# Eight weight buffers and a new order of issue for the first experts of a two-layer transformer, with the first attention reordered ahead of them

## The chip, the cores and the metric

The kernel runs on one core of a Trainium2 chip. A core has five engines that run side by side, each with its own program: TensorE (matrix products), VectorE, ScalarE, GpSimd, and SyncE, which does no arithmetic and issues most transfers between the chip's large memory and the on-chip memory. The engines wait for each other and for transfers by semaphores. In the profile they are PE (with PEld for the loading of a weight tile), DVE, ACT, POOL and SP. The metric is the time of one execution on the device in microseconds; the median of 3 runs of the kernel before is 986.25 us (985.23 to 989.34).

## The reference

The input is 32 sequences of 256 tokens with 128 features, 8192 tokens in all. Two layers follow, each a normalisation, an attention without softmax and a mixture of experts, all from the same normalised rows and added to the input:

```
xn = layernorm(x)
x = x + L0_attn(xn) + L0_ffn(xn)
xn = layernorm(x)
x = x + L1_attn(xn) + L1_ffn(xn)
```

The first attention is linear: q = elu(xn Wq + bq) + 1 and k likewise, 16 heads of 8, kv = sum of k v over a sequence, out = (q kv) Wo. The first feed-forward part has two halves. A shared expert, silu(xn swg) * (xn swu) swd, is computed for every token. Then there are 8 experts with 176 inner features; a softmax of xn gate_w picks two for each token, and the result is the sum of their silu(xn wg) * (xn wu) wd, weighted by the two scores over their sum. The second layer has a causal attention with 8 heads and again 8 experts, top two, with 512 inner features and gelu.

## The kernel before

The tokens stand in 16 groups of 512. The program has four stages that follow each other: the first attention with the shared expert (0 to 252 us of the span), the first experts (252 to 463), the second attention (463 to 715) and the second experts (715 to 988). The order of the work is written out by hand for each engine, in the functions `sync_program`, `tensor_program`, `vector_program`, `scalar_program` and `pool_program`; the tables at the head of the file (`STATS`, `COLUMNS`, `LOGITS`, `ROUTE`, `SENDS`, and `EX_...` for the experts' stage) say in which step, or beside which tile, the small work of the routing and of the next layer stands.

**First attention.** The loop runs over steps 2 to 18; step s works on group s-2 (queries, keys, values, the shared expert) and finishes group s-3 (state, mixing, output). Beside it, one or two later groups are prepared: VectorE makes their statistics (L1058 to L1063), GpSimd the reciprocal deviations `rstd` (L1848), VectorE the shifts, ScalarE the normalised rows `a_rows` (`normalise`, L1550), TensorE transposes these (L568), and ScalarE copies the columns out (L1555). The logits of the gate are multiplied by TensorE and copied by ScalarE (L1568). VectorE chooses the experts, in pieces that the letters of `ROUTE` name: the last ones, "i", "k" and "l" (L1149 to L1191), work out where each expert's rows begin and which expert each tile has; the table of tiles is spread by TensorE (L605) and written in "j" (L1196 to L1198). In each step ScalarE first works on the queries (`queries0`, L1583), which wait for TensorE, and the normalised rows come behind them. GpSimd sends each token's rows to its two experts' places in the buffer `sent` by indirect transfers of 128 rows (L1854), 128 in all, distributed over the steps by `SENDS`.

**First experts.** The rows sent lie in 36 tiles; a tile is two halves of 256 slots, each with an expert of its own. SyncE works through the tiles in order. For tile n it waits until TensorE has transposed tile n-4 (there are four buffers), reads the places of the two halves from a table (L492) and loads the rows (L544, two transfers); waits for the results of tile n-4; stores them to `outs` (L499, two transfers); reads the two experts' numbers (L492) and loads their weights (L555, two transfers) into one of `NSTAGE` = 4 buffers `ex_stage`. TensorE transposes tile n+1 (`rows_to_columns`, L771), multiplies tile n by the gate and up weights (`product`, L778 to L780), and multiplies the hidden features of tile n-1 by the down weights (`down0`, L809). Each of the first products is made of three, from a rounded high part and a low part of rows and of weights: ScalarE makes the high parts (`split_weights`, L1668; `split_rows`, L1674) and VectorE the low parts (L1334, L1340). ScalarE also makes silu (L1683), VectorE the hidden features (L1367), and ScalarE copies the results of tile n-2 out (`results0`, L1701):

```
for n in range(NTILES + 1):
    if n >= 2:
        results0(n - 2)
    if n + 1 < NTILES:
        split_weights(0, n + 1)
        split_rows(0, n + 1, 6)
    if n < NTILES:
        silu(n, 0)
        silu(n, 1)
```

GpSimd gathers results back for the tokens (L1865) when enough tiles are stored, and from tile 11 on VectorE and the other engines also begin the next layer (sums, statistics, columns, logits).

## Time and profile before

| what | value |
|---|---|
| median of 3 runs | 986.25 us |
| the profiled execution | 989.72 us |
| its span | 988.1 us |
| PE busy over the span | 854.7 us (86%) |
| DVE busy | 693.6 us (70%) |
| ACT busy | 568.8 us (58%) |
| POOL busy | 625.4 us (63%) |
| first experts, 252 to 463 us, PE busy | 174.92 us |

All durations come from one profiled execution. "Busy" leaves out register and semaphore instructions and the issue of transfers, so an engine that waits for nothing may still be shown idle. "Idle before" names what ended a wait last. A share over the whole span is a mean over the four stages; what one stage could gain is read in that stage. PEclk is the clock granted to TensorE, as a share of full speed.

### The profile page before, as it was taken

Reading aid. Unit: us, or ns where it says so; the run is one execution under the profiler, and the core shown is the slowest. Engines: PE = TensorE matmul, PEld = TensorE weight load, DVE = VectorE, ACT = ScalarE, POOL = GpSimd, SP = SyncE. Lnnn points to the kernel's source line nnn. Section 1 sums busy time; section 2 is a strip of 40 time slices with the busy share of each in tenths; the row PEclk is TensorE's granted clock in tenths of the full one; section 3 lists DMA queues with packets and bytes.
Section 4 is the critical chain, followed back from the end, with each engine's and each line's share of the span. In section 5 each row is a group of like instructions: output and inputs, shape, how many; then the busy total and the mean of one; then the engine's idle time right before and its main releaser. Section 6 shows DMA issues by size and latency. Waiting matters only on the chain.

```text
span 988.1 us, 22328 instructions
## 1 busy us (share of the span) xinstructions
PE 854.7 (86%) x7923; PEld 761.4 (77%) x7923; DVE 693.6 (70%) x1800; ACT 568.8 (58%) x1184; POOL 625.4 (63%) x607
## 2 busy tenths in 40 slices
PE   5789999989698887887799889887799799999992
PEld 4678788879698887886466666555699799999992
DVE  6878877866455887665578878878754566667774
ACT  4755654444355556554787677465375566766561
POOL 2256767757005647455688877776777777757664
PEclk9999999999799999999899999899899999999997
DMA  9699981121578888764111111111866588799995
GB/s 279 190 408 395 396 309 49 49 83 52 168 230 257 259 256 247 217 190 149 35 39 40 37 36 41 40 35 41 299 193 221 184 284 265 253 311 333 358 330 160
DMA packets 130510, 190.67 MB, mean 193 GB/s; under 512 B 15872, under 2 KB 85504, under 8 KB 130272
## 3 DMA queue, kind: packets, MB, share of 16 engines
q1 hardware_dynamic: 95520, 139.90, 41.9%
q0 software_dynamic: 16832, 34.77, 10.9%
q10 hardware_dynamic: 18048, 14.58, 4.8%
q8 instruction: 64, 1.05, 0.4%
q14 instruction: 46, 0.38, 0.1%
HBM read 110.47 MB, written 80.84 MB: 194 GB/s over the span
## 4 chain that ended last, share of the span: by engine, by line
PE 50%; DVE 12%; SPq 9%; ACT 9%; issue 8%; DMA 7%; POOL 4%; DVEq 0%; ACTq 0%; POOLq 0%
PE pair L832 9%; DMA ex_stage<-in_experts 4%; ACT a_rows L1550 4%; PE pair L699 3%; PE pair L779 3%; PE pair L778 3%; PE pair L780 3%; PE pair L926 3%; POOL back L1951 3%; SPq L492 3%; SPq L544 2%; SPq L499 2%; PE pair L619 2%; PE pair L949 2%; SPq L555 2%
## 5 line engine op out<-in xcount | busy, mean ns | idle before, releaser
L1854 POOL DMA_INDIRECT sent<-a_rows,slot x224 | 221.8, 990 | 98.7 <-issue 51.7
L1865 POOL DMA_INDIRECT ex_joined<-outs,slot x128 | 132.3, 1034 | 115.2 <-PE pair L771 81.5
L1951 POOL DMA_INDIRECT back<-ex_tile_out,address x142 | 155.4, 1095 | 64.7 <-issue 33.6
L1668 ACT ACTIVATE ex_w_hi<-ex_stage 128x768 fp32r<-128x768 f32 (+1 forms) x72 | 67.9, 943 | 154.5 <-DMA ex_stage<-in_experts 153.9
L778 PE MATMUL pair<-ex_x_hi,ex_w_hi 128*128 128x256 f32 x497 | 148.4, 299 | 0.0
L779 PE MATMUL pair<-ex_x_lo,ex_w_hi 128*128 128x256 f32 x497 | 142.3, 286 | 0.0
L780 PE MATMUL pair<-ex_x_hi,ex_w_lo 128*128 128x256 f32 x497 | 142.2, 286 | 0.0
L1334 DVE TENSOR_TENSOR ex_w_lo<-ex_stage,ex_w_hi 128x768 fp32r<-128x768 f32 (+1 forms) x72 | 77.7, 1079 | 88.7 <-ACT ex_w_hi L1668 88.2
L832 PE MATMUL pair<-ex_stage,ex_hid 128*128 128x128 f32 x1136 | 132.5, 275 | 0.0
L832 PEld LDWEIGHTS pair<-ex_stage,ex_hid 128*128 128x128 f32 x1136 | 129.9, 192 | 0.0
L1693 ACT ACTIVATE ex_hid<-pair,ex_stage 128x256 f32<-128x256 f32 x284 | 107.1, 498 | 0.1
L778 PEld LDWEIGHTS pair<-ex_x_hi,ex_w_hi 128*128 128x128 f32 x497 | 96.6, 194 | 0.2 <-ACT ex_hid L1693 0.2
L779 PEld LDWEIGHTS pair<-ex_x_lo,ex_w_hi 128*128 128x128 f32 x497 | 96.6, 194 | 0.0
L780 PEld LDWEIGHTS pair<-ex_x_hi,ex_w_lo 128*128 128x128 f32 x497 | 96.5, 194 | 0.0
L809 PE MATMUL pair<-ex_stage,ex_hid 128*128 128x128 f32 x568 | 73.1, 284 | 8.2 <-DVE ex_hid L1367 7.5
L809 PEld LDWEIGHTS pair<-ex_stage,ex_hid 128*128 128x128 f32 x568 | 69.4, 199 | 9.2 <-issue 8.3
L1848 POOL TENSOR_TENSOR rstd<-variance,minus_half 128x4 f32<-128x4 f32 (+1 forms) x26 | 32.4, 1247 | 54.4 <-DVE variance L1063 54.2
L771 PE MATMUL pair<-consts,ex_tile_in 128*128 128x128 f32 x250 | 40.6, 286 | 26.0 <-DVE ex_x_lo L1340 20.2
L1583 ACT ACTIVATE a_qe<-pair,bq0neg 128x512 f32<-128x512 f32 x16 | 11.0, 688 | 78.0 <-PE pair L621 78.0
L771 PEld LDWEIGHTS pair<-consts,ex_tile_in 128*128 128x128 f32 x250 | 29.3, 146 | 31.1 <-DVE ex_x_lo L1340 28.3
L619 PE MATMUL pair<-a_xT_hi,a_w_hi 128*128 128x512 f32 x112 | 49.7, 444 | 2.4 <-DVE a_xT_lo L1250 2.0
L1367 DVE TENSOR_TENSOR ex_hid<-ex_gate_s,pair 128x512 f32<-128x512 f32 (+1 forms) x72 | 48.7, 677 | 3.8 <-ACT ex_gate_s L1683 2.8
(239 smaller groups left out, 2046.2 us busy)
## 6 DMA issues: line engine op xcount, KB each, us to landing
ex_stage<-in_experts SPq DMA_DIRECT2D x72, 578.0 KB, 5.4
outs<-v_heads SPq DMA_DIRECT2D x8, 4352.0 KB, 33.8
ex_stage<-in_experts SPq DMA_DIRECT2D x72, 320.0 KB, 3.4
ex_tile_in<-sent SPq DMA_DIRECT2D x72, 128.0 KB
outs<-ex_tile_out SPq DMA_DIRECT2D x71, 128.0 KB, 2.4
ex_joined<-back ACTq DMA_DIRECT2D x16, 512.0 KB, 8.2
ex_tile_in<-sent SPq DMA_DIRECT2D x54, 132.0 KB
X<-in_x SPq DMA_DIRECT2D x16, 256.0 KB, 5.5
```

The source lines that it names most:

```text
L619: pe.matmul(o, w0_hi[:, c:c + P], hi, start=True, stop=False)
L771: m = pe.transpose(bank[b][:, s * P:(s + 1) * P], tile_in[i // NTILES][i % NIN][:, s, 0:C], ident)
L778: pe.matmul(o[:, of_half], wh, x_hi[i % 2][:, of_half], start=True, stop=False)
L779: pe.matmul(o[:, of_half], wh, x_lo[i % 2][:, of_half], start=False, stop=False)
L780: m = pe.matmul(o[:, of_half], wl, x_hi[i % 2][:, of_half], start=False, stop=True)
L809: m = pe.matmul(bank[7][:, i * C:(i + 1) * C], hid[n % 2][c][:, i * P:(i + 1) * P], stage[0][n % NSTAGE][:, i // HALF, 2 * F0P + c * C:2 * ...
L832: m = pe.matmul(bank[b][:, s * C:(s + 1) * C], hid[n % 2][c][:, s * P:(s + 1) * P], stage[1][i % NSTAGE][:, s // HALF, F1 + c * C:F1 + (c ...
L1334: dve.tensor_tensor(w_lo[layer][i % NSTAGE][:, 0:k, 0:u], stage[layer][i % NSTAGE][:, 0:k, 0:u], w_hi[i % 2][:, 0:k, 0:u].bitcast(F32), AL ...
L1693: m = act.activation(hid[n % 2][c][:, of_half], bank[c][:, of_half], ACT.Gelu, bias=stage[1][i % NSTAGE][:, h, b1:b1 + 1])
L1854: pool.indirect_dma_start(out=sent[layer], out_offset=bass.IndirectOffsetOnAxis(ap=slot_i[layer][k][:, s, j:j + 1], axis=0), in_=rows[laye ...
L1865: pool.indirect_dma_start(out=joined[g % NJOIN][:, j, k, :], out_offset=None, in_=outs, in_offset=bass.IndirectOffsetOnAxis(ap=slot_i[0][k ...
L1951: pool.indirect_dma_start(out=back, out_offset=bass.IndirectOffsetOnAxis(ap=address[i % NSIDE][:, s // HALF, s % HALF:s % HALF + 1], axis= ...
```

## The change

`NSTAGE` becomes (8, 4): the first experts have eight weight buffers, four as before and four in the place of columns of the first attention that are no longer read. A new number `AHEAD` = 6 says how many tiles SyncE loads ahead of results. SyncE first fills the tails of the experts' regions, then issues the weights of tiles 0 to 7, then waits for all sends, and only then loads the first tile. In its loop the store of tile n-6 and the weights of tile n+2 now stand ahead of the load of tile n.

On ScalarE the weights' rounding of tile n+1 stands ahead of the copy of the results of tile n-2. The roundings of tile 0 and the transposes of its rows move into step 18 of the attention, ahead of the last output there.

In the first attention ScalarE normalises the next group ahead of the queries, and VectorE makes the shifts at the end of the step that made the statistics, where before it was the start of the next. The route's pieces "i", "k" and "l" move apart (first, third slot of step 13 and first slot of step 14), the table of tiles from step 14 to 15, and the sends are distributed a little differently. The main loop begins after the transposes of two groups; those of groups 2 and 3 and the first logits stand inside step 2. Beside the tiles, the next layer's first logits are made by columns (four wide products, a copy, four transposes) in place of 32 narrow products, and its routing is spread over tiles 30 to 36.

```diff
-TABLE = (14, 17)
+TABLE = (15, 17)
-     13: ((0, 3, "g"), (1, 3, "h"), (3, 3, "ikl")), 14: ((1, 3, "j"),)},
+     13: ((0, 3, "g"), (1, 3, "i"), (2, 3, "h"), (3, 3, "k")), 14: ((1, 3, "l"),), 15: ((1, 3, "j"),)},
...
-NSTAGE, NIN, NOUT, NJOIN, NSIDE = 4, 4, 4, 3, 6
+NSTAGE, NIN, NOUT, NJOIN, NSIDE, AHEAD = (8, 4), 4, 4, 3, 6, 6
...
-EX_LOGITS, EX_EXPS, EX_RANKS = 28, 31, 32
-EX_ROUTE = {30: "ab", 31: "c", 32: "de", 33: "fgh"}
+EX_SUMS, EX_LOGITS, EX_EXPS, EX_RANKS = 28, 29, 31, 33
+EX_ROUTE = {30: "a", 31: "b", 32: "c", 33: "d", 34: "ef", 35: "g", 36: "h"}
...
+            def load_weights(layer, n):
+                for h, e in enumerate(load_pair(table_i[layer][0:1, n, 2:4], E - 1)):
+                    sp.dma_start(stage[layer][n % NSTAGE[layer]][:, h, 0:(W0COLS, W1COLS)[layer]],
+                                 t[f"experts{layer}"][bass.ds(e, 1), :, :].rearrange("a p n -> p (a n)")).then_inc(stage_dma[layer][n % NSTAGE[layer]], 16)
...
+            sp.wait_ge(planned, 1)
+            fill_tails(0)
+            for n in range(NSTAGE[0]):
+                if n < NSTAGE[1]:
+                    sp.wait_ge(send_dma[((n + 1) * 2 * W0COLS - 1) // (ST * ROW)], SEND16)
+                else:
+                    sp.wait_ge(xT_lo_here, NG)
+                load_weights(0, n)
+            all_sent(0)
...
-                    if i - NSTAGE >= 0:
-                        sp.wait_ge(out_ready, i - NSTAGE + 1)
...
-                        if n >= NOUT:
-                            put_results(n - NOUT, *places[n - NOUT])
...
+            for n in range(NTILES + AHEAD):
+                back_n = n - AHEAD
+                if back_n >= 0:
+                    sp.wait_ge(out_ready, back_n + 1)
+                    put_results(back_n, *places[back_n])
+                    if back_n + NSTAGE[0] < NTILES:
+                        load_weights(0, back_n + NSTAGE[0])
+                if n < NTILES:
+                    if n >= NIN:
+                        sp.wait_ge(xt_done, n - NIN + 1)
+                    places.append(load_tile(0, n))
...
+            transposes(0, 0, 0)
+            transposes(0, 1, 1)
...
+                if step == LEAD:
+                    transposes(0, 2, 2)
+                    logits(0, (0,), 6, 0)
+                    logits(0, (1,), 6, 1)
+                    transposes(0, 3, 7)
...
+                if step == NG + LEAD:
+
+                    pe.wait_ge(sh_ready, 3 * NG)
+                    rows_to_columns(0, 0, 3)
...
-                for n in STATS[0].get(step - 1, ()):
-                    shifts(0, n)
...
+                for n in STATS[0].get(step, ()):
+                    shifts(0, n)
...
+                if step > LEAD and len(groups) > 0:
+                    normalise(0, groups[0])
                 if new:
                     queries0(g)
...
-                if len(groups) > 0:
-                    normalise(0, groups[0])
...
             for n in range(NTILES + 1):
+                if n + 1 < NTILES:
+                    split_weights(0, n + 1)
                 if n >= 2:
                     results0(n - 2)
                 if n + 1 < NTILES:
-                    split_weights(0, n + 1)
                     split_rows(0, n + 1, 6)
```

How the instructions stand on the engines. SyncE beside tile 4 before: the load of the tile, the store of tile 0, the weights of tile 4 (TENSOR_LOAD reads the table, ISA sets registers).

```order
L492 TENSOR_LOAD table_i0
L544 ISA
L544 DMA ex_tile_in0_118<-sent0 128x2x128
L544 ISA
L544 DMA ex_tile_in0_118<-sent0 128x2x128
L499 DMA outs<-ex_tile_out0_126 128x256 x2
L492 TENSOR_LOAD table_i0
L555 ISA
L555 DMA ex_stage0_114<-in_experts0 128x640
L555 ISA
L555 DMA ex_stage0_114<-in_experts0 128x640
```

SyncE after: the load of tile 5 ends, then the store of tile 0, the weights of tile 8, and the load of tile 6.

```order
L539 DMA ex_tile_in1_119<-sent0 128x2x128
L507 DMA outs<-ex_tile_out0_126 128x256 x2
L500 TENSOR_LOAD table_i0
L512 ISA
L512 DMA ex_stage0_114<-in_experts0 128x640
L512 ISA
L512 DMA ex_stage0_114<-in_experts0 128x640
L500 TENSOR_LOAD table_i0
L539 ISA
L539 DMA ex_tile_in2_120<-sent0 128x2x128
```

The number of instructions for one tile is the same; the weights and the tile that follow a store belong to later tiles than before.

ScalarE beside tiles 2 and 3 before: silu of a tile, the copy of the results, then the rounding of weights (`ex_w_hi`) and of rows (`ex_x_hi`).

```order
L1683 ACTIVATE ex_gate_s0_140<-pair0 128x512
L1683 ACTIVATE ex_gate_s1_141<-pair1 48x512
L1701 ACTIVATE ex_tile_out1_127<-pair3 128x512
L1668 ACTIVATE ex_w_hi0_130<-ex_stage0_114 128x2x384
L1674 ACTIVATE ex_x_hi0_122<-pair3 128x512
L1683 ACTIVATE ex_gate_s0_140<-pair1 128x512
L1683 ACTIVATE ex_gate_s1_141<-pair2 48x512
```

ScalarE after, at the same place.

```order
L1739 ACTIVATE ex_gate_s0_140<-pair0 128x512
L1739 ACTIVATE ex_gate_s1_141<-pair1 48x512
L1630 ACTIVATE ex_w_hi0_130<-ex_stage4_155 128x2x384
L1757 ACTIVATE ex_tile_out1_127<-pair3 128x512
L1636 ACTIVATE ex_x_hi0_122<-pair3 128x512
L1739 ACTIVATE ex_gate_s0_140<-pair1 128x512
L1739 ACTIVATE ex_gate_s1_141<-pair2 48x512
```

The copy and the rounding of the weights have changed places, and the weights lie in the fifth buffer.

VectorE at the start of step 14 before: the end of the route's chain ("l"), then the residual's sum, the state `a0_kvT1`, which TensorE waits for, and the queries.

```order
L1181 TENSOR_TENSOR cells3<-cells1,consts 128x136
L1182 TENSOR_REDUCE tile_of<-cells3 128x1
L1184 TENSOR_SCALAR tile_of<-cells2 128x1
L1185 SCALAR_TENSOR_TENSOR tile_of<-past,tile_of 128x1
L1186 SCALAR_TENSOR_TENSOR tile_of<-consts,tile_of 128x1
L1187 TENSOR_SCALAR tile_of<-tile_of 128x1
L1190 TENSOR_SCALAR spread<-consts,tile_of 128x80
L1191 TENSOR_SCALAR spread<-consts,tile_of 128x80
L1287 TENSOR_TENSOR X<-X,pair3 128x512
L1272 TENSOR_TENSOR a0_kvT1_63<-pair3,consts 128x256
L1257 SCALAR_TENSOR_TENSOR a0_q0_54<-pair0,bq0p1,a0_qe_56 128x512
```

VectorE after: the state stands behind the piece "k", and "l" begins (L1216) only after the keys of step 14.

```order
L1210 TENSOR_SCALAR past<-cells2,consts 128x136
L1211 TENSOR_TENSOR cells1<-past 128x136
L1338 TENSOR_TENSOR X<-X,pair3 128x512
L1323 TENSOR_TENSOR a0_kvT1_63<-pair3,consts 128x256
L1308 SCALAR_TENSOR_TENSOR a0_q0_54<-pair0,bq0p1,a0_qe_56 128x512
L1329 SCALAR_TENSOR_TENSOR a0_sh_s0_66<-a0_sh_s0_66,pair1 128x512
L1334 TENSOR_TENSOR a0_sh_h00_69<-a0_sh_s0_66,pair2 128x512
L1317 SCALAR_TENSOR_TENSOR a0_k0_57<-pair0,a0_ke_59 128x256
L1329 SCALAR_TENSOR_TENSOR a0_sh_s1_67<-a0_sh_s1_67,pair2 128x512
L1334 TENSOR_TENSOR a0_sh_h01_70<-a0_sh_s1_67,pair1 128x512
L1317 SCALAR_TENSOR_TENSOR a0_k0_57<-pair1,a0_ke_59 128x256
L1216 TENSOR_TENSOR cells3<-cells1,cells0 128x136
```

Ten instructions, from L1216 of after on, have moved from ahead of the state to behind the keys.

## Rows read from the trace of the kernel before

**Rows 1.** Busy us (instructions): PE, PEld, DVE, ACT, POOL; then clock, DMA share, GB/s.

```profile
252.00:463.00 211.00, 174.92 (x1410) 168.89 (x1408) 144.27 (x328) 114.67 (x205) 99.27 (x90) 0.96 0.74 228
274.69:336.01 61.32, 53.17 (x444) 51.26 (x442) 37.45 (x67) 33.45 (x59) 21.95 (x22) 1.00 0.81 253
340.00:380.00 40.00, 35.43 (x295) 34.01 (x294) 32.97 (x81) 22.03 (x40) 24.51 (x22) 1.00 0.84 254
860.00:920.00 60.00, 60.00 (x527) 60.00 (x526) 41.55 (x95) 36.82 (x82) 38.36 (x35) 1.00 0.94 316
```

**Rows 2.** Waits, 252 to 463 us: total us, times, longest.

```profile
ACT ex_w_hi L1668 <- DMA ex_stage<-in_experts: 61.6, 27, 8.9
...
PE pair L771 <- DVE ex_x_lo L1340: 15.5, 15, 4.6
```

**Rows 3.** Waits of SyncE's queue, 240 to 463 us.

```profile
SPq L499 <- ACT ex_tile_out L1701: 33.4, 15, 6.2
```

**Rows 4.** Timeline of SyncE: start, us, line, operation, transfer; x2 is two in one.

```profile
252.02 1.48 SPq L544 DMA_DIRECT2D ex_tile_in<-sent  x2
...
271.37 1.02 SPq L499 DMA_DIRECT2D outs<-ex_tile_out  x2
...
274.69 1.31 SPq L544 DMA_DIRECT2D ex_tile_in<-sent  x2
...
310.32 1.31 SPq L544 DMA_DIRECT2D ex_tile_in<-sent  x2
...
313.65 0.90 SPq L555 DMA_DIRECT2D ex_stage<-in_experts  x2
315.25 1.31 SPq L544 DMA_DIRECT2D ex_tile_in<-sent  x2
...
336.01 1.31 SPq L544 DMA_DIRECT2D ex_tile_in<-sent  x2
```

**Rows 5.** Timeline of TensorE: start, us, operation, [idle before <- its end].

```profile
255.54 0.63 PE L771 MATMUL pair<-consts,ex_tile_in 128*128 128x128 f32 x4 [2.40 <-DMA ex_tile_in<-sent]
...
260.75 1.11 PE L771 MATMUL pair<-consts,ex_tile_in 128*128 128x128 f32 x4 [4.58 <-DVE ex_x_lo L1340]
...
270.54 0.60 PE L771 MATMUL pair<-consts,ex_tile_in 128*128 128x128 f32 x4
...
274.92 0.60 PE L771 MATMUL pair<-consts,ex_tile_in 128*128 128x128 f32 x4
...
450.68 0.38 PE L771 MATMUL pair<-consts,ex_tile_in 128*128 128x128 f32 x2
```

**Rows 6.** Waits, 40 to 250 us, first attention.

```profile
ACT a_qe L1583 <- PE pair L621: 75.7, 15, 5.9
...
PE pair L568 <- ACT a_rows L1550: 10.4, 10, 1.5
```

**Rows 7.** Timeline of TensorE, second group of a pair in one step.

```profile
66.33 0.63 PE L568 MATMUL pair<-consts,a_rows 128*128 128x128 f32 x4 [1.39 <-ACT a_rows L1550]
```

**Rows 8.** Steps 14 and 15 of the first attention, columns as rows 1.

```profile
193.72:210.85 17.13, 14.19 (x84) 12.52 (x83) 12.73 (x36) 6.05 (x13) 9.38 (x10) 0.90 0.15 46
210.85:222.76 11.91, 11.91 (x83) 10.85 (x81) 7.17 (x12) 5.73 (x13) 8.16 (x9) 1.00 0.44 124
```

**Rows 9.** Timeline of TensorE in step 14.

```profile
200.74 0.71 PE L663 MATMUL pair<-a_w,a_kvT 128*128 128x128 f32 x4 [2.94 <-DVE a_kvT L1272]
```

**Rows 10.** Timeline of GpSimd: step 15's first send, and the last one.

```profile
212.89 0.96 POOL L1854 DMA_INDIRECT sent<-a_rows,slot  x1 [1.50 <-PE pair L621]
...
248.90 0.96 POOL L1854 DMA_INDIRECT sent<-a_rows,slot  x1 [0.30 <-issue]
```

**Rows 11.** Timeline of SyncE, the fill of the tails.

```profile
208.56 10.29 SPq L512 DMA_DIRECT2D sent<-padding  x8
```

**Rows 12.** DMA issues: KB each, median us to landing.

```profile
ex_stage<-in_experts SPq DMA_DIRECT2D x72, 320.0 KB, 3.4
```

**Rows 13.** Timeline of TensorE ahead of step 2.

```profile
18.50 3.46 PE L575 MATMUL pair<-gates,xT 128*128 128x32 f32 x16
```

More of the change, by code:

```diff
@@ L158, in logits_bank @@
 def logits_bank(layer, step):
-    return (4, 6)[layer] if step == 1 else (6, 2)[layer]
+    return 6 if layer == 0 or step == 1 else 2
 def has_sums(layer, step):
-    return step > 1 and (step in LOGITS[layer] or layer == 1 and LEAD + 2 <= step < NG + LEAD + 2)
+    return step > 1 - layer and (step in LOGITS[layer] or layer == 1 and LEAD + 2 <= step < NG + LEAD + 2)
 def sums_upto(layer, step):
@@ L361, in build @@
         ex = plan_of("ex")
-        stage0 = [ex(f"stage{i}", [P, 2, W0COLS]) for i in range(NSTAGE)]
+        stage0 = [ex(f"stage{i}", [P, 2, W0COLS]) for i in range(NSTAGE[1])]
         tile_in = [ex(f"tile_in{i}", [P, SUB, ROW]) for i in range(NIN)]
@@ L410, in build @@
         in_dma = [sem(f"in_dma{i}") for i in range(NIN)]
-        stage_dma = [sem(f"stage_dma{i}") for i in range(NSTAGE)]
+        stage_dma = [[sem(f"stage_dma{layer}{i}") for i in range(NSTAGE[layer])] for layer in range(2)]
         put_dma = [sem(f"put_dma{i}") for i in range(NOUT)]
@@ new lines, in all_sent, with load_tile @@
+            def all_sent(layer):
+                for s in range(NS):
+                    sp.wait_ge(send_dma[s], SEND16 * (layer + 1))
+                sp.wait_ge(tails_dma, 16 * E * (layer + 1))
+                sp.wait_ge(dummy_dma, 32)
+            def load_tile(layer, n):
+                i = layer * NTILES + n
+                firsts = load_pair(table_i[layer][0:1, n, 0:2], DUMMY + (NDUMMY - 1) * SLOTS)
+                for h, first in enumerate(firsts):
+                    sp.dma_start(tile_in[layer][i % NIN][:, HALF * h:HALF * (h + 1), 0:(C, ROW)[layer]],
+                                 sent[layer][bass.ds(first, SLOTS), :].rearrange("(p s) c -> p s c", p=P)).then_inc(in_dma[i % NIN], 16)
+                return firsts
@@ new lines, in sync_program @@
+            sp.wait_ge(planned, 2)
+            for s in range(EARLY_SUPER + 1):
+                sp.wait_ge(send_dma[s], SEND16 * 2)
+            sp.wait_ge(u1_done, NG)
+            for n in range(NTILES):
+                i = NTILES + n
+                if n == NIN:
+                    fill_tails(1)
+                if n == EARLY_TILES:
+                    all_sent(1)
+                sp.wait_ge(xt_done, i - NIN + 1)
+                if n >= NIN:
+                    sp.wait_ge(side_ready, n - NIN + 1)
+                load_tile(1, n)
+                if n >= NSTAGE[1]:
+                    sp.wait_ge(out_ready, i - NSTAGE[1] + 1)
+                load_weights(1, n)
@@ L714, in tensor_program @@
             pe.wait_ge(const_dma, 16)
-            for n in range(GPS):
-                transposes(0, n, n)
-                if n == 1:
-                    pe.wait_ge(small_dma, NSMALL * 16)
-                if n >= 1:
-                    logits(0, (n - 1,), 4, n - 1)
-            logits(0, (n,), 4, n)
+            transposes(0, 0, 0)
+            transposes(0, 1, 1)
+            pe.wait_ge(small_dma, NSMALL * 16)
             pe.wait_ge(consts_made, 1)
@@ L1303, in vector_program @@
                     add_output0(x)
-                for n in STATS[0].get(step - 1, ()):
-                    shifts(0, n)
+                if step == LEAD:
+                    for n in STATS[0][1]:
+                        shifts(0, n)
                 if old:
                     state0(e)
+                if step == NG + LEAD:
+                    split_weights(0, 0)
+                    split_rows(0, 0, 3)
                 if new:
```

204 lines of the change are left out of this document (97 added, 107 removed), and 4 rows, old and new, of the table SENDS.

## The prediction

> **What bounds the kernel now.** I read the busy time by stretch first, then the waits of the first experts, then the timelines of SyncE and TensorE there, and last the attention ahead of them. In the first experts (252 to 463 us) TensorE is busy for 174.92 of 211.00 us, VectorE for 144.27 and ScalarE for 114.67; in the second experts TensorE has 60.00 of 60.00 [rows 1]. So no arithmetic engine fills the first experts: something feeds them too slowly. The waits say what: ScalarE stood 61.6 us, 27 times, for the weights' DMA before it could round them; TensorE's largest wait, 15.5 us, is for VectorE's low part of the rows, which follows ScalarE [rows 2]. SyncE, which issues the weights, stood 33.4 us, 15 times, for results of ScalarE [rows 3]. That is a ring: four weight buffers tie a load to the result of a tile shortly before it.
>
> The reader should then look at SyncE's cycle where it hardly waits. From 274.69 to 336.01 it starts 13 loads of tiles: 12 cycles in 61.32 us, 5.11 each. The cycle from 310.32 to 315.25 takes 4.93: the tile's load is 1.31 of it, the weights 0.90, and the rest is the store, the two table loads and register work [rows 4]. TensorE's own period, with nothing waited for, is 274.92 less 270.54, 4.38 us; over the stage, though, tile 1's transposes start at 260.75 and tile 35's at 450.68, 34 periods of 5.59 us [rows 5]. So 5.59 is what there is, 4.38 is TensorE's floor, and about 5 is what SyncE can issue.
>
> **The eight weight buffers and SyncE's order.** Removed is the tie to four buffers: weights n+2 now follow the results of tile n-6. Nothing is taken from SyncE's work on a tile: two tile loads, two stores, two weight loads and two table loads stay, in another order. Its cycle therefore keeps a floor of 4.93; the mean of 5.11 holds some waits that may go; I take 5.0. The transfers of that stretch are 253 GB/s over 5.11 us, 1.29 MB a tile; at the 316 GB/s that the second experts move they need 4.1 us [rows 1], so they do not bind at 5.0, though a share of 0.81 to 0.84 is not far from it.
>
> Six tiles and eight weight pairs are issued ahead, so the cycle counts from the first result. Call the start of tile 1's transposes T, 260.75 before. The first store started at 271.37, T+10.6 [rows 4, 5]; there SyncE's iteration for tile 6 starts now. 28 cycles of 5.0 are 140; the last two have no weights and take 5.0 less the 1.60 between 313.65 and 315.25, 3.4 each. Tile 35 is issued in the last 1.3 us and lands 3.5 us after its issue, as tile 0 did (252.02 to 255.54 [rows 4, 5]). Its transposes thus start at T+10.6+140+6.8+2.2 = T+159.6, where before it was T+189.9. Gain within the stage: 30.3 us.
>
> **Weights rounded ahead of the results' copy.** On ScalarE one instruction changes place with another. What is queued behind the rounding is now the copy of the results, and behind that SyncE's store and its later weights. With weights two tiles ahead of their use the rounding waits for nothing and costs nothing; what it brings to VectorE's low part earlier lies inside the 5.0. If that cover is gone, each late weight also delays results: the slower rival below.
>
> **The attention.** (a) The next group's normalisation goes ahead of the queries on ScalarE, where ScalarE waits 75.7 us, 15 times, about 5 each, for TensorE; its four instructions lie in that wait. TensorE waited 10.4 us for these rows, 10 times [rows 6]; three of the ten are second groups of a pair, which stay, 1.39 in the row at 66.33 [rows 7], so 10.4 less 4.2 goes: -6.2, with bounds 0 (VectorE's shifts come late instead) and -10.4. (b) Step 14 takes 17.13 us where step 15 takes 11.91, at a granted clock of 0.90 against 1.00 [rows 8], since the long chain of the route on VectorE stands ahead of the state, which TensorE awaits for 2.94 us [rows 9]. The chain is now in three pieces in three slots, two of them where VectorE has slack. I take the whole 5.2; the other bound is 0. Together step 15 starts 11.4 earlier, at 199.5. (c) GpSimd's sends run one every 1.26 us: in step 15 the first starts at 212.89, 2.04 after TensorE's step, and the 29th, the last, at 248.90 [rows 10]. Now 28 remain from step 15 on: the last starts at 201.5+27*1.27 = 235.8, 13.1 earlier, and tile 0, issued 3.1 after it as before, lands 3.5 later, at 242.4. Without (a) and (b) only one send, 1.3, is gained. (d) By then SyncE has filled the tails (8 writes, 10.29 us from 208.56 [rows 11]; the table moves a step later while the steps come earlier, so about 208 again) and issued eight weight pairs at 1.60: done at 232, hidden.
>
> Before, tile 1's transposes followed tile 0's landing after 5.21 us, of which 4.58 was waiting for the rounding and the low part [rows 5]. The last output of the attention stands in that place now, and the weights of tile 0 are there; I take 4.2 (bounds 0.6 and 5.2). T is then 246.6: 14.2 earlier than before. Bounds: 0, if the attention's gains are given back, and 18.
>
> The Trainium skill (DMA: Bandwidth & Descriptors, section Queues, rings and completion order) says that SyncE owns one ring on each DMA engine and that each engine takes descriptors in ring order. By it tile 0's load would queue behind sixteen weight loads of 320 KB [rows 12], which speaks against the change; at the 253 GB/s of [rows 1] these need 20.7 us from 219, until 240, against an issue at 239, so the sum by it would be 1 to 5 us higher.
>
> **The start and the rest.** The main loop begins after two transposes; two transposes and the 32 narrow logits of the first groups, 3.46 us for 16 of them [rows 13], move behind its first queries. What leaves the front is put back inside step 2: I take 0, bounds -3.5 and +6.9. The next layer's first logits by columns replace one more block of 32 by wide products and transposes that pass through ScalarE; at 5.0 TensorE has slack for either, so 0, with bounds -3.5 and +2.
>
> **The sum.** -14.2 and -30.3 are -44.5, on the profiled execution's 989.72 us: 945.2. That execution lies 3.5 above the median of 986.25, which gives 942. The later stages are unchanged in work.
>
> **Rivals.** First, SyncE's issue does not bind and TensorE does: 34 periods of 4.38 are 148.9 against 189.9, a gain of 41.0, with the 14.2 together 55: 931. For it speaks that the tie was to results; against it SyncE's 4.93. Second, the attention gives its gain back (sends or shifts late, tile 0 behind the weights): only the 30.3 counts, 956. Against it speaks the idle time into which the moved work goes. Third, the tiles keep 5.59, because VectorE, busy for 32.97 of 40.00 us later in the stage, and transfers at a share of 0.84 [rows 1] are what really ends last: only the 14.2 counts, 972. For it speaks that TensorE's own waits are small beside ScalarE's; against it the 12 cycles at 5.11. Fourth, both fall: within 0.5%. Fifth, slower: the rounding ahead of the copy holds results for late weights, the results hold SyncE's store, and the weights are issued behind that store, so the ring feeds itself. One turn spans five tiles (results n-6, weights n+2, rounded beside the results n-1), so it decides only where a turn passes 30 us, a period over 6.0 (5.59 plus 14.2/34). With 6.5 the stage takes 31 more, less 14.2: 1003. Weights landing 3.4 us after their issue [rows 12] make a turn of about 15, hence it is improbable.
>
> **How the numbers follow.** Forecast 0.47, its own range 934 to 952 (the bounds of the start and of T near their middle, and 4.93 to 5.11 over 28 cycles, 5 us); TensorE binds 0.16; the attention's gain lost 0.17; tile rate kept 0.12; nothing 0.04; slower 0.04. The range 927 to 968 leaves out the last three, 0.20. About 0.5%, 5 us, is what a measurement of this kernel tells from no change; faster by more 0.92, within it 0.04, slower 0.04.
>
> **What would show it.** Right: SyncE's tile loads about 5.0 apart with hardly a wait; ScalarE's 61.6 us for weights nearly gone; tile 1's transposes near 247 and tile 35's near 406; step 14 at about 12 us; TensorE's 10.4 us for the rows down to some 4. A cycle of 4.4 shows the first rival; T near 260 the second; periods of 5.6 with VectorE or a landing last, the third; roundings that wait for weights, with results and SyncE's store behind them, the slower one. I would be most wrong if something other than SyncE's issue sets the cycle.

## The result, and the profile after

The changed kernel takes 952.62 us (median of 10 runs, 946.53 to 959.64) against 986.03 (984.07 to 991.57): a ratio of 0.9654, 95% interval 0.9623 to 0.9685. Its profiled execution took 949.40 us with a span of 947.8, 40.3 less than the span before.

Where the 40.3 us went is read from three places that both traces have: the start of step 18 of the attention (the state's products, L657 before, L693 after), the transposes of tile 1 and those of tile 35.

| stretch | before | after | difference |
|---|---|---|---|
| start to step 18 | 246.55 | 235.82 | -10.7 |
| step 18 to tile 1 | 14.20 | 15.15 | +1.0 |
| tile 1 to tile 35 | 189.93 | 164.51 | -25.4 |
| tile 35 to the end | 537.4 | 532.3 | -5.1 |

TensorE after, which answers to [rows 5]: tile 0, the output that now follows it, tile 1, three tiles from the middle of the stage, and tile 35.

```profile
244.67 1.08 PE L646 MATMUL pair<-consts,ex_tile_in 128*128 128x128 f32 x4 [6.56 <-DMA ex_tile_in<-sent]
...
247.68 3.46 PE L733 MATMUL pair<-a_w,a_sh_h 128*128 128x128 f32 x24
250.97 0.60 PE L646 MATMUL pair<-consts,ex_tile_in 128*128 128x128 f32 x4
...
302.79 0.63 PE L646 MATMUL pair<-consts,ex_tile_in 128*128 128x128 f32 x4
308.29 0.63 PE L646 MATMUL pair<-consts,ex_tile_in 128*128 128x128 f32 x4 [0.95 <-DMA ex_tile_in<-sent]
...
358.97 0.63 PE L646 MATMUL pair<-consts,ex_tile_in 128*128 128x128 f32 x4 [1.03 <-DMA ex_tile_in<-sent]
...
415.48 0.38 PE L646 MATMUL pair<-consts,ex_tile_in 128*128 128x128 f32 x2
```

SyncE after, as [rows 4]: the end of tile 0 to 5's loads, the first store, and loads of tiles 6 and 33.

```profile
241.08 12.44 SPq L539 DMA_DIRECT2D ex_tile_in<-sent  x12
259.85 0.96 SPq L507 DMA_DIRECT2D outs<-ex_tile_out  x2
261.49 0.89 SPq L512 DMA_DIRECT2D ex_stage<-in_experts  x2
263.07 1.32 SPq L539 DMA_DIRECT2D ex_tile_in<-sent  x2
...
400.38 1.31 SPq L539 DMA_DIRECT2D ex_tile_in<-sent  x2
```

From 263.07 to 400.38 there are 27 cycles of 5.09 us. The waits after, from 235 to 425 us: SyncE for results, TensorE for a tile, VectorE for ScalarE's rounding of weights. ScalarE's wait for the weights' DMA, 61.6 us in [rows 2], no longer stands among them.

```profile
SPq L507 <- ACT ex_tile_out L1757: 18.4, 6, 6.3
...
PE pair L646 <- DMA ex_tile_in<-sent: 13.2, 11, 6.6
...
DVE ex_w_lo L1295 <- ACT ex_w_hi L1630: 5.0, 5, 1.9
```

The reader should see three parts in the stage. A period of tiles is the time from one tile's transposes to the next tile's. From tile 2 on, ten of the first eleven periods are 4.36 to 4.40: TensorE runs at its floor on what was issued ahead. From 302.79 to 358.97 eleven periods sum to 56.2, 5.11 each, and the transposes wait for a tile's landing: the tiles loaded ahead are used up and SyncE's cycle sets the pace. After that the next layer's work fills TensorE, which is busy for 53.40 of the last 56.51 us. In sums of the 34 periods from tile 1 to tile 35:

| periods | before | after |
|---|---|---|
| first twelve (tile 1 to 13) | 60.9 | 51.8 |
| next eleven (13 to 24) | 57.5 | 56.2 |
| last eleven (24 to 35) | 71.5 | 56.5 |

So the middle hardly changed, and the gain came from both ends.

### The profile page after: what moved, and what is told of

It reads as the page before. It is cut to its first block, busy times and chain, and to the rows that moved or that the text cites. A ratio compares the mean times of both kernels' runs of the same rounds, so it can differ in the third digit from the quotient of the medians.

```text
span 947.8 us, 22338 instructions
## 1 busy us (share of the span) xinstructions
PE 840.0 (89%) x7927; PEld 749.6 (79%) x7927; DVE 690.7 (73%) x1800; ACT 574.8 (61%) x1185; POOL 626.0 (66%) x607
## 4 chain that ended last, share of the span: by engine, by line
PE 53%; DVE 14%; issue 8%; ACT 8%; SPq 7%; DMA 6%; POOL 3%; DVEq 0%; ACTq 0%; POOLq 0%
PE pair L866 9%; PE pair L813 4%; PE pair L814 4%; PE pair L812 4%; PE pair L733 3%; PE pair L843 3%; PE pair L963 3%; ACT a_rows L1595 3%; DMA ex_stage<-in_experts 2%; PE pair L646 2%; SPq L500 2%; PE pair L986 2%; SPq L539 2%; POOL back L2008 2%; PE pair L653 2%
## 5 line engine op out<-in xcount | busy, mean ns | idle before, releaser
L866 PE MATMUL pair<-ex_stage,ex_hid 128*128 128x128 f32 x1136 | 132.5, 275 | 0.0
L866 PEld LDWEIGHTS pair<-ex_stage,ex_hid 128*128 128x128 f32 x1136 | 129.9, 192 | 0.0
L843 PE MATMUL pair<-ex_stage,ex_hid 128*128 128x128 f32 x568 | 69.6, 275 | 1.6 <-DVE ex_hid L1414 0.9
L843 PEld LDWEIGHTS pair<-ex_stage,ex_hid 128*128 128x128 f32 x568 | 66.4, 192 | 2.2 <-issue 1.2
L1301 DVE TENSOR_TENSOR ex_x_lo<-pair,ex_x_hi 128x512 fp32r<-128x512 f32 x72 | 49.0, 680 | 20.1 <-ACT ex_x_hi L1636 19.6
L1595 ACT ACTIVATE a_rows<-X,shift,rstd 128x128 f32<-128x128 f32 x112 | 45.7, 487 | 28.9 <-DVE shift L1105 28.9
L1739 ACT ACTIVATE ex_gate_s<-pair 128x512 f32<-128x512 f32 (+1 forms) x72 | 42.1, 587 | 27.3 <-PE pair L814 24.5
```

What stands on the lines that cost most here:

```text
L843: m = pe.matmul(bank[7][:, i * C:(i + 1) * C], hid[n % 2][c][:, i * P:(i + 1) * P], stage[0][n % NSTAGE[0]][:, i // HALF, 2 * F0P + c * C: ...
L866: m = pe.matmul(bank[b][:, s * C:(s + 1) * C], hid[n % 2][c][:, s * P:(s + 1) * P], stage[1][n % NSTAGE[1]][:, s // HALF, F1 + c * C:F1 + ...
L1595: m = act.activation(r[:, (g % GPS) * GT + j, 0:C], X[:, n, :], ACT.Identity, bias=shift[:, n:n + 1], scale=rstd[:, n:n + 1])
```

## The experiments

Each was timed beside the kernel before, whose median was 988.21, 987.47 and 986.41 us in the three sets. The places above (step 18, tile 1, tile 35) are read in each run's trace; they show a few us that the medians, with intervals of half a per cent, do not separate.

### One edit undone on ScalarE

```diff
 for n in range(NTILES + 1):
-    if n + 1 < NTILES:
-        split_weights(0, n + 1)
     if n >= 2:
         results0(n - 2)
     if n + 1 < NTILES:
+        split_weights(0, n + 1)
         split_rows(0, n + 1, 6)
```

> The changed kernel with one edit undone: on ScalarE the copy of the results of tile n-2 stands ahead of the rounding of the weights of tile n+1 again. Theory (the buffers and SyncE's order broke the ring; this order only matters while weights are late): the stage keeps its 164.5 us from the transposes of tile 1 to those of tile 35, within 3 us; the time stays at 950 to 956. Rival (this order is what shortened the stage, since VectorE's low part comes earlier): the period goes back towards 5.59, the stage takes 15 to 25 us more, 968 to 978.

Measured: 958.19 us, ratio 0.9683 [0.963, 0.9735]; tile 1 to tile 35 takes 171.7 us in place of 164.5, the last eleven periods 61.9 in place of 56.5. That lies between the two expectations. Two other runs that leave this stage as the changed kernel has it take 165.2 and 166.2 for it, so in the traces the order is worth 5 to 7 us. The medians do not settle it: the four executions here are 954.0, 954.4, 962.0 and 962.4, and the profiled one, of 962.4, began step 3 of the attention 6.6 us late, ahead of all that this edit touches. With the copy first VectorE waits for the rounding, 31.6 us where the changed kernel has 5.0:

```profile
DVE ex_w_lo L1295 <- ACT ex_w_hi L1630: 31.6, 26, 2.2
```

### Four buffers

`NSTAGE = (4, 4)` and `AHEAD = 4`, all else as changed.

> The changed kernel with four weight buffers and SyncE four tiles ahead; ScalarE's order and the attention as changed. Theory (the ring over four buffers is what cost the time): from the transposes of tile 1 to those of tile 35 it takes 182 to 192 us in place of 164.5, ScalarE waits 40 us or more for weights again, 970 to 980. Rival (the order on ScalarE and the early start carry the gain): under 172 us, 952 to 960. Second rival (rounding ahead of the copy feeds the ring with late weights): over 195 us, slower than 985.

Measured: 1034.38 us, ratio 1.0506 [1.0436, 1.0576]; the stage takes 244.8 us, a period of 7.2. That is the second rival's number: far slower than before. Its cause does not follow yet, since two things had changed at once. With four tiles ahead the load of tile n stands behind the store of tile n-4, and TensorE waited mostly for tiles:

```profile
PE pair L646 <- DMA ex_tile_in<-sent: 68.6, 30, 3.8
ACT ex_w_hi L1630 <- DMA ex_stage<-in_experts: 53.2, 30, 3.5
```

So three more runs took these apart. In the first two SyncE's loop has its order of before (tile n, store n-4, weights n) with four buffers; they differ in ScalarE's order alone. The third has eight buffers, with `AHEAD = 4`.

> The changed kernel with four weight buffers and SyncE's loop in its order of before (tile n, store n-4, weights n), so that only a late weight, not a late tile, can hold the ring; ScalarE rounds weights ahead of the copy, as in the changed kernel. Rival of the prediction (rounding ahead of the copy holds results for late weights and the ring feeds itself): the stage from the transposes of tile 1 to those of tile 35 takes 195 us or more, 985 or slower. Theory (the ring costs what it cost before, and order on ScalarE is worth some 7 us at most either way): 172 to 186 us, 960 to 975.

> As the run with four buffers and SyncE's old loop, with ScalarE's old order too, so that of the change only the attention, the seam and the next layer's work remain. Theory (SyncE's cycle of 5.1 with a ring of four): the first twelve periods from tile 2 on sum to about 61 us as before in place of 51.8, the middle eleven to 57, the last eleven to between 56 and 66; 963 to 972. If the order on ScalarE is what matters with four buffers, this run is 15 us or more under the other; if not, within 6.

> The changed kernel with eight weight buffers and SyncE four tiles ahead in place of six: the load of tile n then stands behind the store of tile n-4, whose results come only one iteration before tile n is wanted. Theory (in the run with four buffers and four ahead, TensorE waited 68.6 us for tiles: the late tile, not the late weight, made its period of 7.0): the period stays near 7, the stage takes 230 us or more, 1015 to 1035. Rival (there it was the weights): with eight buffers the period falls to 5.2 or less, 952 to 965.

Measured, with four buffers and the rounding ahead of the copy: 1022.44 us, ratio 1.0347 [1.0313, 1.0381], stage 233.8. With four buffers and the copy first: 970.84, ratio 0.9836 [0.9807, 0.9865], stage 184.9. So the prediction's slower rival holds with four buffers. The same exchange of two instructions that gains 5 to 7 us of the stage with eight buffers loses 49 with four. The reason is a ring, a chain of waits that comes back to where it began; one turn is the time of one round. The ring can be followed in the run with the rounding first: first SyncE's store, weights and next store, then ScalarE's rounding, which waits for those weights, and the copy behind it.

```profile
294.74 0.84 SPq L507 DMA_DIRECT2D outs<-ex_tile_out  x2
296.43 0.89 SPq L512 DMA_DIRECT2D ex_stage<-in_experts  x2
...
301.56 0.85 SPq L507 DMA_DIRECT2D outs<-ex_tile_out  x2
```

```profile
300.20 0.84 ACT L1630 ACTIVATE ex_w_hi<-ex_stage 128x768 fp32r<-128x768 f32 x1 [4.05 <-DMA ex_stage<-in_experts]
300.95 0.58 ACT L1757 ACTIVATE ex_tile_out<-pair 128x512 f32<-128x512 f32 x1
```

One turn takes 6.82 us and moves the work by one tile only: the weights n follow the results n-4, and ScalarE rounds the weights n ahead of copying the results n-3. With the copy first the rounding stands behind it, so the next copy that waits for it is the one after: the turn spans two tiles. ScalarE's wait for weights falls from 115.4 us to 48.9, in the order of the two runs:

```profile
ACT ex_w_hi L1630 <- DMA ex_stage<-in_experts: 115.4, 30, 5.4
```

```profile
ACT ex_w_hi L1630 <- DMA ex_stage<-in_experts: 48.9, 28, 3.4
```

Eight buffers with four tiles ahead: 1024.80, ratio 1.0352 [1.0286, 1.0418], stage 239.2. So the theory held there: the weights were early, and the late tile made the pace. The periods alternate (5.91, 7.80, 5.92, 9.56 and so on), and the trace shows why:

```profile
319.35 0.85 SPq L507 DMA_DIRECT2D outs<-ex_tile_out  x2
321.04 0.89 SPq L512 DMA_DIRECT2D ex_stage<-in_experts  x2
322.62 1.32 SPq L539 DMA_DIRECT2D ex_tile_in<-sent  x2
...
333.44 0.85 SPq L507 DMA_DIRECT2D outs<-ex_tile_out  x2
```

```profile
326.64 0.63 PE L646 MATMUL pair<-consts,ex_tile_in 128*128 128x128 f32 x4 [3.64 <-DMA ex_tile_in<-sent]
...
330.59 2.12 PE L843 MATMUL pair<-ex_stage,ex_hid 128*128 128x128 f32 x16
```

```profile
327.30 0.60 ACT L1636 ACTIVATE ex_x_hi<-pair 128x512 fp32r<-128x512 f32 x1 [3.61 <-PE pair L646]
...
332.81 0.60 ACT L1757 ACTIVATE ex_tile_out<-pair 128x512 f32<-128x512 f32 x1 [0.66 <-PE pair L843]
```

The store of tile k at 319.35 lets the load of tile k+4 go, its rows are transposed at 326.64 and rounded at 327.30. Behind those transposes TensorE has the product of tile k+2 with the down weights (330.59), and behind the rounding, one iteration later, ScalarE has the copy of that result (332.81, which waits for TensorE last); its store is at 333.44. That is 14.1 us for two tiles, 7.0 each. With six ahead the same turn would span four tiles, by this turn 3.5 us each, and does not bind. What decides in these runs is the number of tiles between a result and the next result that waits for what it released. The rounding first is worth 5 to 7 us of the stage with eight buffers and six ahead and loses 49 without both; eight buffers and six ahead keep most of their gain without it (958.19), while eight buffers lose theirs without the six (1024.80). Eight buffers with four ahead and the copy first were not run.

From the run with four buffers and the copy first one also reads how the whole divides. It keeps of the change the attention, the seam and the next layer's work: 970.84. Its three parts of the stage are 59.5, 56.8 and 68.5. Eight buffers, six ahead and SyncE's new order bring the median to 958.19 (-12.7) and the parts to 53.0, 56.8 and 61.9; ScalarE's order brings it to 952.62 (-5.6, which the intervals do not separate) and the parts to 51.8, 56.2 and 56.5. So the first part's gain belongs mostly to the buffers and the distance ahead, and the last part's to these, ScalarE's order and, as the next run shows, the next layer's products.

### The next layer's work

```diff
-EX_SUMS, EX_LOGITS, EX_EXPS, EX_RANKS = 28, 29, 31, 33
-EX_ROUTE = {30: "a", 31: "b", 32: "c", 33: "d", 34: "ef", 35: "g", 36: "h"}
+EX_SUMS, EX_LOGITS, EX_EXPS, EX_RANKS = -1, 28, 31, 32
+EX_ROUTE = {30: "ab", 31: "c", 32: "de", 33: "fgh"}
```

and the 32 narrow products in place of the products by columns.

> The changed kernel with the next layer's work beside tiles 28 to 36 as before: one block of 32 narrow products for the first logits at tile 28, and the routing in tiles 30 to 33. In the profile of the changed kernel the periods of tiles 24 to 35 sum to 56.5 us, before to 71.5; this run asks whose that is. Theory A (the logits by columns and the spread routing carry it): they sum to 66 us or more here, 960 to 967. Theory B (the buffers and SyncE's order carry it, since SyncE waited for results there before): under 60 us, 952 to 956.

Measured: 957.17 us, ratio 0.9696 [0.9657, 0.9735]. The last eleven periods sum to 59.6, which is theory B's; the time is just above its 956. The sum is 3.1 us longer, and one period alone, the one with the first logits, is 3.8 longer: 9.37 in place of 5.57. The rows show the logits' products, each time with the down products behind them, here and then in the changed kernel (by columns they are 32 as well, of 128 columns each, and not four); last comes the stretch of those down products here:

```profile
387.72 3.65 PE L600 MATMUL pair<-gates,xT 128*128 128x32 f32 x32
391.20 3.51 PE L843 MATMUL pair<-ex_stage,ex_hid 128*128 128x128 f32 x16
```

```profile
387.71 1.08 PE L606 MATMUL pair<-xT,gates 128*32 128x128 f32 x32
388.72 2.05 PE L843 MATMUL pair<-ex_stage,ex_hid 128*128 128x128 f32 x16
```

```profile
391.20:394.50 3.30, 3.30 (x18) 3.30 (x18) 1.03 (x2) 1.01 (x2) 0.00 (x0) 0.54 0.98 320
```

The narrow products take 2.6 us more, and behind them the granted clock is 0.54, where the changed kernel has 1.00 (388.72 to 390.61), so the down products take 1.5 us more too. In the kernel before the same two rows take 3.76 and 3.66 (416.79 and 420.38), in its longest period, 10.47. The way from tile 35 to the end takes 536.4 us in place of 532.3; but in four other runs that leave the routing as changed (those with one table read, the output first, both, and the rows behind the queries) it takes 532.1 to 535.8, so these 4 us are not shown to be the edit's. The routing's new places are thus not shown to be worth anything by themselves.

### The attention's order

The normalised rows on ScalarE behind the queries again:

```diff
-                if step > LEAD and len(groups) > 0:
-                    normalise(0, groups[0])
                 if new:
                     queries0(g)
...
                 if old:
                     mixing0(e)
+                if step > LEAD and len(groups) > 0:
+                    normalise(0, groups[0])
```

> The changed kernel with the normalised rows on ScalarE behind the queries again, the shifts and all else as changed. The prediction gave this order 6.2 us in steps 3 to 9 and the start of the kernel 0; in the traces step 3 begins 3.3 us earlier and steps 3 to 9 gain 3.1 us. If the order is worth 3, the way from step 3 to step 10 takes 3 us more than in the changed kernel (117.5 us there) and step 3 begins at 33 as there, 954 to 957; if 6, it takes 6 more and the shifts cost what is missing; if 0, the order is worth nothing and the shifts' place made the difference.

Measured: 957.01 us, ratio 0.9698 [0.9632, 0.9764]. Step 3 begins at 33.41 and step 11 at 154.03, 120.6 us, against 117.5 in the changed kernel: the order is worth 3.1. It costs 1.1 in step 3 (17.9 us behind the queries, 19.0 ahead of them) and gains 0.6 to 1.2 in five of the next six. With the old order steps 3 to 10 take what they took before, each within 0.05 us, so the shifts' new place alone brought nothing there. The worth also hangs on chance: in four of the twelve profiled executions with the new order, whose attention is the same up to there, step 8 takes 17.3 us at a granted clock of 0.90 where the changed kernel's trace has 15.7 at 1.00. In step 3 of the changed kernel the rows, and behind them now the queries, wait for VectorE's shift:

```profile
36.44 1.65 ACT L1595 ACTIVATE a_rows<-X,shift,rstd 128x128 f32<-128x128 f32 x4 [2.51 <-DVE shift L1105]
```

### SyncE's table reads, and the seam

Two runs take away what the profile after shows as the next waits. In the first SyncE reads a tile's places and experts in one read, with the weights:

```diff
+            def load_row(n):
+                row = load_pair(table_i[0][0:1, n, :], DUMMY + (NDUMMY - 1) * SLOTS)
+                places.append(row[0:2])
...
-                for h, e in enumerate(load_pair(table_i[layer][0:1, n, 2:4], E - 1)):
+                for h, e in enumerate(load_row(n) if layer == 0 else load_pair(table_i[layer][0:1, n, 2:4], E - 1)):
...
-                firsts = load_pair(table_i[layer][0:1, n, 0:2], DUMMY + (NDUMMY - 1) * SLOTS)
+                firsts = places[n] if layer == 0 else load_pair(table_i[layer][0:1, n, 0:2], DUMMY + (NDUMMY - 1) * SLOTS)
```

> The changed kernel with one table read a tile on SyncE in place of two: the places and the experts of a tile are read together with its weights, two tiles ahead. Theory (SyncE's issue, 5.07 us a tile, sets the middle of the stage): its cycle falls by about 0.7, to 4.3 to 4.5, TensorE's waits for tile loads there (6.1 us) go, and from tile 13 on the period is TensorE's; the stage takes 156 to 160 us in place of 164.5: 944 to 949. Rival (the transfers are the bound, at a DMA share of 0.86 to 0.92): the stores and loads take longer to issue or land, the cycle stays near 5.0, 952 to 953.

Measured: 948.21 us, ratio 0.96 [0.9549, 0.9651]; the stage takes 162.2, so less was gained there than expected. The middle eleven periods fall from 56.2 to 48.1, so SyncE's issue was their bound, and the transfers were not: from 260 to 360 us the DMA engines have a share of 0.94 and 291 GB/s while TensorE is busy for 97.57 of 100.00.

```profile
260.00:360.00 100.00, 97.57 (x848) 97.37 (x846) 82.60 (x180) 68.08 (x115) 58.66 (x50) 1.00 0.94 291
```

The gain was given back in one place: the period at tile 25 is 11.74. VectorE waits there for a join's gathered results, and TensorE for the low part of rows that VectorE makes behind it.

```profile
357.21 1.28 DVE L1442 SCALAR_TENSOR_TENSOR X<-ex_joined,gates_tok,X 128x128 f32<-128x128 f32 x4 [3.30 <-DMA ex_joined<-outs,slot]
```

```profile
362.25 1.11 PE L598 MATMUL pair<-consts,ex_rows 128*128 128x128 f32 x4 [4.68 <-DVE ex_x_lo L1306]
```

In the second run the transposes of tile 0 stand behind the last output of the attention:

```diff
-                if step == NG + LEAD:
-                    pe.wait_ge(sh_ready, 3 * NG)
-                    rows_to_columns(0, 0, 3)
...
                 if old:
                     output0(e)
+                if step == NG + LEAD:
+                    pe.wait_ge(sh_ready, 3 * NG)
+                    rows_to_columns(0, 0, 3)
```

> The changed kernel with the transposes of tile 0 behind the last output of the attention on TensorE, where the changed kernel has them ahead of it and TensorE stands 6.56 us for the tile's landing with the output (5.0 us at a lowered clock) still to do. Theory: the output fills the wait, tile 1's transposes start at about 247.5 in place of 250.97, and everything after comes 3 to 4 us earlier: 948 to 950. Rival (the start of the stage is not on the path, since SyncE's cycle sets its end): the first result comes earlier, SyncE's cycle too, but the end moves by less than 1 us: 952 to 953. A second rival: the wait moves to the rounding and the low part of tile 0's rows, and only 1 to 2 us are gained.

Measured: 951.46 us, ratio 0.9605 [0.9545, 0.9664], which does not separate it from the changed kernel. In the trace the way from step 18 to tile 1 is 11.99 in place of 15.15, as the theory had it. The output takes its 2.84 us again, where after the wait of 6.56 it took 3.46; the granted clock of the stretch is 0.87 in place of 0.77:

```profile
238.37:250.36 11.99, 6.92 (x51) 5.89 (x50) 3.02 (x5) 2.44 (x4) 0.96 (x1) 0.87 0.40 139
```

Step 18 itself lay 2.5 us later in this execution (1.6 of it the slow step 8 named above), which hides the gain in its span (949.6).

### A better version

> The changed kernel with one table read a tile on SyncE and the transposes of tile 0 behind the last output. If the two gains are apart from each other (2.3 us of the stage from the read, 3.2 us ahead of it from the output), the stage takes about 162 us, the way from the last attention step to tile 1's transposes 12 in place of 15, and the time is 945 to 948. Rival (an earlier start only makes the next layer's join of results, for which VectorE waited at tile 25, later by as much): no more than the read alone, 948 to 950.

> As the run with both, and the joins of the next layer's groups 4 to 7 on VectorE one tile later, with their statistics. Theory (with SyncE's cycle out of the way, the period of 11.74 at tile 25 is VectorE waiting for the gather of a join, and with it TensorE): that period falls to 5.8 or less and the last eleven periods from 62 to 55 to 58: 939 to 944. Rival (the gathers of GpSimd are the pace of the last third wherever the joins stand): the wait moves one tile on, and nothing is gained, 945 to 949.

> As the run before it, with only four pairs of weights ahead of the sends' end, the other four issued between the first tiles. In the runs with four pairs ahead tile 0 is issued 3.09 us after the start of the last send, in those with eight 4.2 to 5.4. Theory (the weights on the way delay the landing of the last sends): 3.1 us here too, and all after it 1 to 2 us earlier, 938 to 943. Rival (the delay is SyncE's own): 4.2 us or more stay.

The first has both edits above, the second also

```diff
-EX_JOIN = {n + half: g for g, n in enumerate((11, 13, 16, 18, 21, 23, 26, 28)) for half in range(2)}
-EX_STATS = {13: 0, 15: 1, 18: 2, 20: 3, 23: 4, 25: 5, 28: 6, 30: 7}
+EX_JOIN = {n + half: g for g, n in enumerate((11, 13, 16, 18, 22, 24, 27, 29)) for half in range(2)}
+EX_STATS = {13: 0, 15: 1, 18: 2, 20: 3, 24: 4, 26: 5, 29: 6, 31: 7}
```

Both edits: 947.84 us, ratio 0.9583 [0.952, 0.9647]; stage 162.6, step 18 to tile 1 in 10.87, the period at tile 25 still 11.57. Against the read alone (948.21) the output's place shows in the trace and not in the time; whether it is worth its 3 us is not settled. With the joins later: 942.16, ratio 0.9526 [0.9457, 0.9595]; the period at tile 25 is 5.33 and the time in that theory's range, the last eleven periods, 58.4, a little above its 58; the stage takes 158.8. That is the fastest version, 10 us under the changed kernel's median.

With four of the eight weight pairs issued after the first tiles: 942.33, ratio 0.9545 [0.9481, 0.9608], no faster. Its theory on the sends held: tile 0 is issued 2.65 us after the start of the last send, where runs with eight pairs ahead have 4.2 to 5.4 and runs with four 3.09. But the first periods become 4.7 and 4.9, and the time is the same.

## Why the prediction was right or wrong

The time, 952.6, lies in the range, 10.6 above the 942 forecast and just outside the 934 to 952 that the prediction gave its likeliest mechanism. That mechanism, a cycle of SyncE near 5.0, was there: 5.09. Several terms were off, and some of them cancelled.

**The stage: 25.4 us in place of 30.3.** The cycle was right, the use made of it not: the prediction let it set all 34 periods, and it set the middle eleven. In the first third TensorE ran at 4.37 on tiles issued ahead, faster than the sum had it. At the end tile 35's load is issued at 407.16, which is T+156.2 where the sum has T+156.1, but its transposes come only at 415.48, 8.3 us later, since TensorE was behind with the next layer's work. The step that failed is the one from "lands 3.5 us after its issue" to "Its transposes thus start at": a tile that has landed still waits for the engine. The first rival's 4.38 in turn lacked the next layer's work: with one table read, where SyncE no longer binds, the stage takes 162.2, and with the joins later 158.8, where 34 periods of 4.38 would be 149.

**ScalarE's order, costed at nothing, was worth 5 to 7 us** in the stage. The step "what it brings to VectorE's low part earlier lies inside the 5.0" held only where SyncE's cycle bound: of the 7.2 us between the two traces 5.4 are in the last eleven periods.

**The slower rival.** Its mechanism is real. The prediction counted its turn with eight buffers, five tiles, and there it does not bind. The runs with a shorter turn show such rings at 6.8 us for one tile (late weights) and at 14.1 for two (a late tile), and both kernels are slower than before.

**The attention: 10.7 in place of 11.4 to step 18,** out of other terms; that the sum came so near is luck. (a) was mis-sized: 3.1 in place of 6.2. TensorE's wait for the rows fell as forecast, from 10.4 to 3.8, but ScalarE now waits for the shifts with the queries behind it, the bound that the prediction named (from 40 to 240 us):

```profile
ACT a_rows L1595 <- DVE shift L1105: 24.0, 6, 6.2
```

The start, costed at 0, gave 3.3: step 3 begins at 32.94 in place of 36.23. Twelve of the thirteen executions with the new start begin it between 32.2 and 33.9, one at 39.57; the kernel before has one trace, and no run undid this edit, so the term stays a reading. (b) gave 4.6 of 5.2: step 14 takes 12.52 us at a clock of 1.00, where [rows 8] had 17.13 at 0.90. No run undid the route's new places, but every one of the thirteen has 12.5 there.

```profile
187.34:199.86 12.52, 12.16 (x82) 10.89 (x81) 11.59 (x33) 5.91 (x13) 9.61 (x10) 1.00 0.16 53
```

(c) The last send starts at 236.38, forecast 235.8.

**The seam: tile 1 at 250.97, 9.8 earlier in place of 14.2.** Of the miss of 4.4, 0.6 is the sends' and 1.6 that tile 0 is issued 4.70 after the last send in place of 3.1. The rest is that tile 1 follows tile 0's landing after 6.3 in place of 4.2: the step "The last output of the attention stands in that place now" took the output as a cover, while it had become what TensorE still had to do after the landing. The Trainium skill (DMA: Bandwidth & Descriptors, section Queues, rings and completion order) says that descriptors on one DMA engine are taken in ring order, and by it the prediction weighed tile 0's load standing behind the weights. No run here shows such a wait: the load landed 3.6 us after its issue, as before (3.5), and in the 4 us before that issue (237 to 241) the DMA engines' share was 0.38, so there was little left to stand behind. What came late was the landing of the sends, for which SyncE waited, and the runs with four pairs ahead show that the weights are the cause.

**The next layer's logits and routing, costed at 0 with bounds -3.5 and +2, gave 3 to 4** in the stage; what they gave behind it is not told from the spread of the executions. The step "at 5.0 TensorE has slack for either" fails for the narrow products: with the lower clock behind them they make a period of 9.4 to 10.5 us.

**From the profile to the median.** -3.5 was taken over from before, whose profiled execution lay above its median. The one after lies 3.2 below its own, so 6.4 of the 10.6 us by which the median was missed come from this conversion. In the profiled execution itself the forecast was 945.2 and the time 949.4: a miss of 4.2, from +4.4 ahead of tile 1, +4.9 in the stage and -5.1 behind it. The sum had put the last at 0, so that the miss is no larger is partly luck.

## What to carry to other kernels

Where a queue's next load waits for a result, count the tiles from a result to the next result that waits for what it released: a turn of the ring divided by that number is its period, and an instruction moved by one place on another engine can change the number. Buffers, distance ahead and order are then one decision: the distance alone undone gave 1024.8 us, with the buffers undone too it was 1022.4 to 1034.4, against 986 with nothing done. And a rate that is right must still be asked where it binds: the sum by one rate over a whole stage missed that its ends belonged to the prefetch and to another engine.

## What the runs showed of the hardware

Products of 512 columns take 0.63 us at the start of the kernel and about 0.4 later; when they change differs from one execution to another, for the same code: at 20.27 us in the changed kernel, at 36.1 in the run with the copy first, whose step 3 begins 6.6 us later (39.57 against 32.94). The granted clock of that stretch reads 1.00 all the same, in the last row below as in the changed kernel, so there the durations tell more than that column. A row of the changed kernel, and then three products and the stretch of the run with the copy first:

```profile
20.27 0.41 PE L655 MATMUL pair<-a_xT_hi,a_w_lo 128*128 128x512 f32 x1
```

```profile
35.65 0.63 PE L653 MATMUL pair<-a_xT_hi,a_w_hi 128*128 128x512 f32 x1
36.08 0.48 PE L654 MATMUL pair<-a_xT_lo,a_w_hi 128*128 128x512 f32 x1
36.40 0.39 PE L655 MATMUL pair<-a_xT_hi,a_w_lo 128*128 128x512 f32 x1
```

```profile
16.40:39.10 22.70, 21.07 (x79) 18.70 (x80) 9.96 (x40) 12.12 (x28) 4.08 (x6) 1.00 0.69 180
```

In two traces TensorE's clock fell right behind products of 32 columns, though the engine was busy without a gap: for 3.59 of 3.59 us at a granted clock of 1.00 in the kernel before, and for 3.48 of 3.48 in the run with the next layer's old work. In the stretch behind them the granted clock was 0.51 and 0.54, near 1.2 GHz, the lower of its two levels. Behind the products by columns, 1.01 of 1.01 us, it stayed at 1.00.

The indirect sends and the weights' loads are on different queues, and yet eight weight pairs on the way delayed the landing of the last send: SyncE, which waits for it, issues tile 0 4.2 to 5.4 us after that send's start in place of 2.65 to 3.09.
